# Windowed cross-attention: batch 0's shifted values copied inside the table, and two column copies moved to GpSimd

**Profiler page.** One profiled execution on the slowest core, in us unless ns is written; L12 is line 12 of the kernel. 1 busy time (PEld: TensorE's weight loads), 2 busy tenths in 40 slices (PEclk: granted clock), 3 DMA queues, 4 the chain that ended last, 5 costly groups with the idle time before them and its releaser, 6 DMA issues.

```text
span 121.5 us, 2719 instructions
## 1 busy us (share of the span) xinstructions
PE 115.1 (95%) x882; PEld 108.7 (89%) x882; DVE 99.9 (82%) x185; ACT 95.9 (79%) x237; POOL 87.1 (72%) x62
## 2 busy tenths in 40 slices
PE   6979999999999999999999999999999999999960
PEld 6868989979999999999999999999999999988840
DVE  2799699989887879979797869797979798897720
ACT  4469789899998979988989789898997989692310
POOL 3004992856659794979898949798989894949910
PEclk9999999999999999999999999999999999999997
DMA  2888334870656798579962665589672202020252
GB/s 62 217 342 267 89 90 119 192 309 7 260 170 179 175 242 286 166 186 216 351 192 89 206 217 162 159 210 329 220 245 80 86 0 86 0 86 5 86 201 77
DMA packets 11237, 20.24 MB, mean 167 GB/s; under 512 B 1600, under 2 KB 2880, under 8 KB 11216
## 3 DMA queue, kind: packets, MB, share of 16 engines
q1 hardware_dynamic: 10896, 19.57, 52.5%
q10 hardware_dynamic: 320, 0.43, 1.2%
HBM read 10.29 MB, written 4.19 MB: 119 GB/s over the span
## 4 chain that ended last, share of the span: by engine, by line
PE 83%; DVE 7%; POOL 2%; DMA 1%; issue 1%; ACT 1%; DVEq 0%; POOLq 0%
PE q_ps L1482 20%; PE o_ps L1482 15%; PE a_ps L1582 14%; PE v_ps L1552 9%; PE k_ps L1552 9%; PE kv_ps L1482 6%; POOL wv L609 2%; PE k_ps L1582 2%; DMA idx_sb<-idx_all 1%; PE kv_ps L1605 1%; PE kv_ps L1526 1%; PE o_ps L1502 1%; PE v_ps L1514 1%; DVE wq_hl L1077 1%; DVE table L1094 1%
## 5 line engine op out<-in xcount | busy, mean ns | idle before, releaser
L598 POOL TENSOR_TENSOR wv<-v_sb,w_sb 128x1536 f32<-128x1536 f32 x14 | 39.5, 2823 | 2.6 <-DVE w_sb L1182 1.7
L1192 DVE TENSOR_TENSOR prod<-k_ps,q_sb 128x768 f32<-128x768 f32 x32 | 30.6, 956 | 8.0 <-PE k_ps L1552 6.5
L588 POOL TENSOR_TENSOR xT_hl<-xT,xT_hl 128x512 fp32r<-128x512 f32 x16 | 20.6, 1290 | 22.1 <-ACT xT_hl L768 19.8
L1482 PE MATMUL q_ps<-wq_hl,xT_hl 128*128 128x256 f32 x192 | 26.1, 284 | 0.2 <-DVE wq_hl L1077 0.2
L1200 DVE TENSOR_REDUCE score<-prod 128x96 f32<-128x1536 f32 x15 | 26.2, 1744 | 0.0
L1482 PEld LDWEIGHTS q_ps<-wq_hl,xT_hl 128*128 128x128 f32 x192 | 24.4, 188 | 1.3 <-DVE wq_hl L1077 0.5
L801 ACT ACTIVATE v_sb<-v_ps 128x768 f32<-128x768 f32 x31 | 25.2, 813 | 0.1
L1582 PE MATMUL a_ps<-ident,wv 128*128 128x128 f32 x174 | 21.4, 273 | 0.0
L1482 PE MATMUL o_ps<-wo_hl,aT_hl 128*128 128x256 f32 x156 | 20.6, 281 | 0.0
L1482 PEld LDWEIGHTS o_ps<-wo_hl,aT_hl 128*128 128x128 f32 x156 | 19.4, 188 | 0.2
L1582 PEld LDWEIGHTS a_ps<-ident,wv 128*128 128x128 f32 x174 | 19.4, 141 | 0.1
(11 more groups left out here) (136 smaller groups left out, 148.7 us busy)
## 6 DMA issues: line engine op xcount, KB each, us to landing
xT<-x_cols SPq DMA_DIRECT2D x16, 256.0 KB, 3.9
x_sb<-x_rows SPq DMA_DIRECT2D x8, 512.0 KB, 5.1
out<-x_sb SPq DMA_DIRECT2D x15, 256.0 KB, 3.3
table<-kv_hi SPq DMA_DIRECT2D x12, 126.0 KB
table<-kv_lo SPq DMA_DIRECT2D x12, 126.0 KB
table<-kv_hi SPq DMA_DIRECT2D x9, 128.0 KB, 2.6
table<-kv_lo SPq DMA_DIRECT2D x9, 128.0 KB, 2.8
cT<-ctx_cols SPq DMA_DIRECT2D x1, 396.0 KB, 7.2
```

The source lines that it names most:

```text
L588: nc.gpsimd.tensor_tensor(xT_hl[:, g % 2, 1].rearrange("p s k t -> p (s k t)"), xT[:, g % 2].rearrange("p s k t -> p (s k t)"), xT_hl[:, g ...
L598: nc.gpsimd.tensor_tensor(wv[:, g % 2, :].rearrange("p (a d) -> p a d", d=HD), v_sb[:, g % 2, :].rearrange("p (a d) -> p a d", d=HD), w_sb ...
L1192: nc.vector.tensor_tensor(prod[:, s, :].rearrange("p (j d) -> p j d", j=WIN), k_win[:, 0:WIN * D].rearrange("p (j d) -> p j d", j=WIN), q_ ...
L1482: last = nc.tensor.matmul(to, columns[:, x, k, :], weights_hl[:, y, k, :], start=(n == 0 and k == 0), stop=(n == len(PARTS) - 1 and k == K ...
```

**Old kernel.**

| what | before |
|---|---|
| time, median of 3 runs | 125.04 us (123.42 to 126.04) |
| time of the profiled execution | 123.25 us |
| its span | 121.5 us |
| TensorE busy | 115.1 us (95%), 882 matmuls |
| VectorE busy | 99.9 us (82%) |
| ScalarE busy | 95.9 us (79%) |
| GpSimd busy | 87.1 us (72%) |
| mean granted TensorE clock | 0.994 |

**Task.**

```python
q = split(rmsnorm(x_tokens, gamma_q) @ Wq.T)          # B=8, T=512, D=256, 16 heads of 16
kn = rmsnorm(ctx, gamma_kv)
k = split(kn @ Wk.T); v = split(kn @ Wv.T)
mask = (jnp.abs(ctx_pos - ctx_index_per_token[:, :, None]) <= 1)[:, None]
scores = jnp.einsum('bhqd,bhkd->bhqk', q, k) / math.sqrt(hd)
w = jnp.where(mask, jnp.square(jax.nn.relu(scores)), 0.0)
denom = jnp.maximum(w.sum(-1, keepdims=True), EPS_DEN)
out = jnp.einsum('bhqk,bhkd->bhqd', w / denom, v)
return x_tokens + out.transpose(0, 2, 1, 3).reshape(B, T, D) @ Wo.T
```

**Patch.** In batch 0 the values of window position 1 are no longer projected. The row r of position 1 is the row r-1 of position 2, and its row 0 is row 1 of position 0, so four transfers (two for the high half, two for the low half) copy them inside the table once positions 0 and 2 are there, and the first gather of values waits for them. GpSimd rounds the columns of positions 1 and 2 and corrects those of position 2. On ScalarE, VectorE and SyncE some work changes its order: the weight roundings come earlier on ScalarE, each of the two query weight halves has its own count, the zero rows and the load of the columns of pair 2 come ahead of the four transfers, that of pair 3 behind them.

```diff
+                def place_first_values():
+                    for half in (0, BLK):
+                        if half == 0:
+                            sp.wait_ge(first_v_high, 1)
+                            sp.wait_ge(hi_ready, 1)
+                        else:
+                            sp.wait_ge(first_v_low, 1)
+                            sp.wait_ge(lo_ready, 1)
+                        sp.dma_start(table[half + 1:half + BLK, 0, 1, D:2 * D].bitcast(F32),
+                                     table[half:half + BLK - 1, 0, 2, D:2 * D].bitcast(F32)).then_inc(first_v_here, 16)
+                        sp.dma_start(table[half:half + 1, 0, 1, D:2 * D].bitcast(F32),
+                                     table[half + 1:half + 2, 0, 0, D:2 * D].bitcast(F32)).then_inc(first_v_here, 16)
...
-                for g in range(2):
-                    sp.wait_ge(cols_split, g + 1)
-                    load_columns(g + 2)
...
                 zero_rows()
+                sp.wait_ge(cols_split, 1)
+                load_columns(2)
+                place_first_values()
+                sp.wait_ge(cols_split, 2)
+                load_columns(3)
...
+                pool.wait_ge(ctx_first, 16)
+                for j in range(1, WIN):
+                    nc.gpsimd.tensor_copy(first_twice(0, j), first_rows(j)).then_inc(first_cT_high[j], 1)
+                pool.wait_ge(first_cT_high[2], 1)
+                nc.gpsimd.tensor_tensor(first_twice(1, 2), first_rows(2), first_twice(0, 2).bitcast(F32),
+                                        ALU.subtract).then_inc(first_cT_split[2], 1)
                 columns_low(0)
                 square_contexts()
                 columns_low(1)
+                square_edges()
                 split_wo()
...
-                for j in range(WIN):
-                    first_columns_high(j)
+                first_columns_high()
                 wkv_hi(0)
+                spread_columns(0)
+                wkv_hi(1)
                 ctx_sqrt(0, first_norms)
-                wkv_hi(1)
+                wq_hi(0)
                 context_root_square(0, first_norms)
                 columns_high(0)
-                wq_hi()
-                spread_columns(0)
+                wq_hi(1)
                 for j in range(WIN):
                     first_keys_high(j)
...
+                context_high(1)
                 columns_high(1)
                 first_values_high(0)
-                context_high(1)
-                first_values_high(1)
+                first_values_high(2)
                 columns_high(2)
-                first_values_high(2)
...
-                for j in range(WIN):
-                    first_columns_low(j)
+                first_columns_low(0)
+                first_columns_low(1)
+                wkv_low(0)
                 dve.wait_ge(squares_summed, 1)
                 ctx_variance(0, first_norms, k_win[0:ROWS, 0:(WIN + 1) * BLK:BLK])
                 norms = ctx_norms(0, first_norms, ROWS)
-                wkv_low(0)
+                wkv_low(1)
                 norms[0]()
-                wkv_low(1)
...
                 product(0, 0)
+                context_low(1, 1)
                 first_values_low(0)
-                context_low(1, 1)
+                first_values_low(2)
                 product(0, 1)
-                first_values_low(1)
-                first_values_low(2).then_inc(lo_ready, 1)
...
                 keys(0, 0)
                 first_products(first_values[0], 0, D, [0, 1, 2]).then_inc(first_v_ready, 1)
-                first_products(first_values[1], 1, D, [0, 1, 2]).then_inc(first_v_ready, 1)
+                first_products(first_values[2], 2, D, [0, 1, 2]).then_inc(kv_ready, 1)
                 keys(0, 1)
-                first_products(first_values[2], 2, D, [0, 1, 2]).then_inc(kv_ready, 1)
                 kv_project(1)
                 query(1)
                 keys(1, 0)
                 pe.wait_ge(lo_ready, 1)
+                pe.wait_ge(first_v_here, 64)
                 values(0, 0)
```

More of the change, by code:

```diff
@@ L196, in window_attention, with first_rows, first_twice @@
         first_hl = table[:, B, :, :].rearrange("p j n -> p (j n)").rearrange("p (x j k m) -> p x j k m", x=2, j=WIN, k=KC)
+        first_cT = cT[:, 0, :].rearrange("p (k r) -> p k r", k=KC)
+        def first_rows(j):
+            return first_cT[:, :, j:j + BLK].unsqueeze(2).to_broadcast([P, KC, 2, BLK])
+        def first_twice(x, j):
+            return first_hl[:, x, j, :, :].rearrange("p k (h r) -> p k h r", h=2)
         wo_last = c_rows[:, :, :].rearrange("p u d -> p (u d)")[:, 0:KC * D].rearrange("p (k n) -> p k n", k=KC)
         aT_last = xT
-        first_cT = cT[:, 0, :].rearrange("p (k r) -> p k r", k=KC)
         sq_mem = c_rows[:, :, :].rearrange("p u d -> p (u d)")
@@ L215, in window_attention @@
         first_keys = (a_ps[:, 0:D], o_ps[:, 0:D], kv_ps[:, 0:D])
-        first_values = (v_ps[:, 0, 0:D], v_ps[:, 1, 0:D], a_ps[:, D:2 * D])
+        first_values = {0: v_ps[:, 0, 0:D], 2: v_ps[:, 1, 0:D]}
         prior_banks = (a_ps, k_ps[:, 0, :])
@@ L309, in window_attention @@
         edge_here = sem("edge_here")
-        first_cT_high = sem("first_cT_high")
-        first_cT_split = sem("first_cT_split")
+        first_cT_high = [sem(f"first_cT_high{j}") for j in range(WIN)]
+        first_cT_split = [sem(f"first_cT_split{j}") for j in range(WIN)]
         first_k_ready = sem("first_k_ready")
@@ L316, in window_attention @@
         first_v_high = sem("first_v_high")
+        first_v_low = sem("first_v_low")
+        first_v_here = sem("first_v_here")
         cols_high = sem("cols_high")
@@ L581, in square_contexts, with square_edges @@
                     last.then_inc(cT_squared, 1)
+                def square_edges():
                     edges = edge_columns.unsqueeze(2).to_broadcast([P, KC, P // B, B])
@@ L701, in wkv_hi, with wq_hi @@
                                      scale=gkv_sb[:, k:k + 1]).then_inc(wkv_high, 1)
-            def wq_hi():
+            def wq_hi(k):
                 act.wait_ge(wq_here, 16)
-                for k in range(KC):
-                    last = nc.scalar.activation(wq_hl[:, 0, k, :], wq_raw[:, k, :], ACT.Copy, scale=gq_sb[:, k:k + 1])
-                last.then_inc(wq_high, 1)
+                nc.scalar.activation(wq_hl[:, 0, k, :], wq_raw[:, k, :], ACT.Copy, scale=gq_sb[:, k:k + 1]).then_inc(wq_high, 1)
             def near():
@@ L744, in kv_high, with first_columns_high @@
                                          scale=c_rms_all[0:rows, at:at + 1]).then_inc(hi_ready, 1)
[L746 to L750, removed]
+                def first_columns_high():
+                    nc.scalar.activation(first_twice(0, 0), first_rows(0), ACT.Copy).then_inc(first_cT_high[0], 1)
                 def first_keys_high(j):
@@ L758, in first_values_high @@
                 def first_values_high(j):
-                    act.wait_ge(*((kv_ready, 1) if j == WIN - 1 else (first_v_ready, j + 1)))
+                    act.wait_ge(*((first_v_ready, 1) if j == 0 else (kv_ready, 1)))
                     nc.scalar.activation(table[:, 0, j, D:2 * D], first_values[j], ACT.Copy,
                                          scale=first_rms[:, j:j + 1]).then_inc(
-                        hi_ready if j == WIN - 1 else first_v_high, 1)
+                        first_v_high if j == 0 else hi_ready, 1)
                 def columns_high(g):
@@ L978, in other @@
                 columns_high(1, 1, 16)
-                wq_hi()
+                for k in range(KC):
+                    wq_hi(k)
                 def square_tokens(b, i):
@@ L1075, in wq_low @@
             def wq_low(k):
-                dve.wait_ge(wq_high, 1)
+                dve.wait_ge(wq_high, k + 1)
                 nc.vector.scalar_tensor_tensor(wq_hl[:, 1, k, :], wq_raw[:, k, :], gq_sb[:, k:k + 1],
@@ L1092, in first_columns_low @@
                 def first_columns_low(j):
[L1093 to L1098, removed]
+                    dve.wait_ge(first_cT_high[j], 1)
+                    nc.vector.tensor_tensor(first_twice(1, j), first_rows(j), first_twice(0, j).bitcast(F32),
+                                            ALU.subtract).then_inc(first_cT_split[j], 1)
                 def first_keys_low(j):
@@ L1106, in first_values_low @@
                 def first_values_low(j):
-                    dve.wait_ge(*((hi_ready, 1) if j == WIN - 1 else (first_v_high, j + 1)))
-                    return nc.vector.scalar_tensor_tensor(
+                    dve.wait_ge(*((first_v_high, 1) if j == 0 else (hi_ready, 1)))
+                    nc.vector.scalar_tensor_tensor(
                         table[BLK:P, 0, j, D:2 * D], first_values[j][BLK:P, :], first_rms[BLK:P, j:j + 1],
-                        table[BLK:P, 0, j, D:2 * D].bitcast(F32), ALU.mult, ALU.subtract)
+                        table[BLK:P, 0, j, D:2 * D].bitcast(F32), ALU.mult, ALU.subtract).then_inc(
+                        first_v_low if j == 0 else lo_ready, 1)
```

(2 more changed lines are left out.)

**Forecast.** TensorE was taken to bound the kernel; 1.1 us gained before the first gather of values and 1.1 us waited there for transfers sum to zero, give or take 0.7 us: 124.9 us, range 123.5 to 126.2 us.

**After the run.** Run time went up by 2.2%.

The changed kernel is slower: 126.76 us (126.18 to 127.43, 4 runs) against 124.61 us (the three runs of the kernel before and one more), a ratio of 1.022 with a 95% interval of 1.016 to 1.027, so the loss is clear of the noise, but whether it is over 2% is not settled. The time lies outside the range that was given. The ratios here leave out executions over 1.5% above the fastest of their kernel, while the medians count all. TensorE does less, 113.6 us in 876 matmuls against 115.1 us in 882, but the span of the profiled execution went from 121.5 to 124.4 us: TensorE waits more.

A forecast was written before the change was run, and what follows sets the result against it.

The forecast's parts named there:

- The first query was to start near 10.9 us: Before the first gather: ScalarE rounds second-half weights at 6.85 instead of 7.79 us; about 0.45 of 0.9 us kept.
- GpSimd's copies were taken as free: Ahead of the first query: GpSimd takes two of three column copies from ScalarE; no cost was counted for this.
- The transfers were to land at 19.0 to 19.8 us: Before the first gather: fourth transfer issued near 17.0 us, gather starts near 19.3 us as before; 1.1 us waited.
- what the dropped projection saves: Before the first gather of values: one of three batch 0 value projections goes, about 0.7 us.
- What follows the first gather of values: After the gather at about 19.3 us: bound by TensorE and unchanged.
- The slower case: Fourth pair's column load queues behind the transfers; value copies and first weighing slip 0.5 to 1 us; about 126.5 us.
- A loss of over 2%: Whole kernel: slower by over 2%, chance 0.06; within 2% had 0.89, faster by over 2% 0.05.
- the two ideas: Before the first gather: one value projection dropped, about 0.7 us; column copies moved to GpSimd, about 0.45 us kept.

**Why the prediction was wrong.**

The prediction was 124.9 us, about as before, and the kernel took 126.76 us. The main cause of the measured 2.2% is the new order of work on ScalarE and VectorE, which sets instructions of VectorE beside a long one of GpSimd; no term of the prediction had it. With all added and moved work taken back and only the order left, the kernel was still 1.3% slower (1.007 to 1.020); with only the order taken back, and GpSimd's column work and the transfers kept, the loss fell from 2.2% to 0.5% (0.0 to 0.9%; by the medians over all executions, which spread more in that kernel, from 1.7% to 1.0%).

How the order costs time is in the rows. VectorE's corrections of the query weights read two tensors in SBUF, and so does its correction of batch 1's context. In every kernel of this case the first of the pair of weight corrections and the context's correction end 0.15 to 0.29 us behind GpSimd's 1.3 us correction of the columns, whenever they start; the other weight correction takes 0.47 us where GpSimd is done by then.

- In the old order GpSimd ran from 9.30 to 10.60 us. VectorE spent the first part of that time on the small steps of the norms, at 0.15 us each from 9.20 us on; the weight corrections began at 10.06 us and took 1.22 us for the pair.
- In the new order VectorE corrects the key and value weights ahead of the norms' first steps. ScalarE waits for these steps before it rounds the columns, so the columns, and with them GpSimd, come later, while the query weight corrections begin at nearly the same time. With the order alone changed, ScalarE rounded the columns at 9.21 us instead of 8.59 us, GpSimd ran from 9.90 to 11.18 us, and the pair began at 10.09 us and took 1.77 us. In the changed kernel all of it came about 0.5 us later still: GpSimd ran from 10.43 to 11.70 us, and the pair took 1.75 us.
- The correction of batch 1's context, moved ahead by one instruction, took 1.32 us instead of 0.64 us, and in the changed kernel TensorE waited 0.62 us for it.

One more instruction of GpSimd, whose result nobody uses, set beside the weight corrections of the old kernel, made the pair 2.23 us long. So it is GpSimd that lengthens them, and the order only decides when they meet. That kernel was 0.7% slower (0.2 to 1.1%).

- **The first query was to start near 10.9 us, 0.45 us early, since ScalarE rounds the weights sooner: this step failed.** ScalarE did round the second half earlier, at 6.73 us instead of 7.79 us, but the query started at 12.42 us, 1.08 us late. VectorE, not ScalarE, sets that start. The estimate took VectorE's durations from the old rows as if they were its own. But 0.35 us of the old 1.22 us was already waiting (0.826 us for the held one of the pair, 0.473 us for the other), and in the new order it was 0.88 us (1.352 less 0.471 us).
- **GpSimd's copies were taken as free; they were not.** Beside them VectorE's two instructions for the spread matrix took 0.94 and 0.80 us instead of 0.68 and 0.42 us, and with the copies back on ScalarE and VectorE the first query came at 11.95 us. But another part of this profile's 12.42 us is a load that landed 0.24 us later. With the copies on GpSimd and that load in time, in the kernel that projects position 1 again, the query came at 12.05 us, against 11.91 us with the copies back too, so the copies' own share of the delay is nearer to 0.1 us. What they cost in all is not pinned down: taking them back brought the loss from 2.2% to 1.1% with the transfers in place, and from 1.5% to 1.3% without.
- **The transfers were to land at 19.0 to 19.8 us and to eat up what the dropped projection saves: right in kind, late in time.** They landed at 20.44 us, 1.66 us after the last issue (the 2.8 us that the prediction took as the most is a median, of larger transfers), and the gather waited 0.3 us. The rounded high halves were there at 16.41 us instead of 15.0 us, and the sum left out that the low halves need VectorE's corrections, which ended at 17.92 us behind the held correction of the context. With the columns back on the other engines the kernel took 1.1% more than before with the transfers and 1.3% more without them, so no gain or loss of theirs shows there; the intervals leave room for about 1 us either way.
- **What follows the first gather of values was to stay unchanged: this failed too.** TensorE waited 0.85 us for the first keys of batch 1, whose rows' low halves left at 21.87 us instead of 20.37 us, one of the three issues taking 1.77 us. Most of the later start comes with the new order and not with the transfers, since these rows left at 21.51 us with the order alone changed. It is not enough for a wait: with the order back and the transfers kept they left at 22.05 us, were issued in 1.89 us, and TensorE did not wait. With the columns back the longest of the three issues took 1.31 us and the wait was 0.09 us. So the wait goes with the slow issue. That it was the landing of these rows is argued from the times, and why one issue took so long is open.
- **The slower case was named with 126.5 us, close to the measured 126.76 us, but for another reason,** the load of the fourth pair's columns holding up ScalarE. ScalarE's rounding of these columns waited 0.19 us for the load, so this is no hit. A loss of over 2% was given a chance of 0.06 because only the transfers were seen as a danger.

The Trainium skill, page "SBUF — State Buffer", section "Who interferes with whom", says that a VectorE instruction with two SBUF inputs and a GpSimd instruction that reads SBUF exclude each other for a whole instruction, the later one being blocked. The trace agrees in that the held corrections end 0.15 to 0.29 us behind GpSimd's whatever their start; but that is less than the 0.47 us that an unheld weight correction takes, so either a part of it runs beside GpSimd's or the recorded times are rough. The same section exempts instructions with at most one SBUF input outside certain fast modes, and VectorE's corrections of the first keys agree, which have PSUM for their other tensor: 0.49 to 0.50 us each in the changed kernel while GpSimd squared contexts from 11.95 to 13.98 us, and 0.49 us each before. Two inputs are not the whole story, though: VectorE's cast for the spread matrix has one tensor input, and in all four kernels where GpSimd subtracted columns beside it, it ended 0.28 us behind that subtraction and took 0.72 to 0.80 us instead of 0.42 us. What in the cast makes it so, no run here separates.

**What to carry to other kernels.**

Before an instruction is moved on VectorE or GpSimd, look at what the other of the two runs at that time. In this kernel an instruction of VectorE with two inputs in SBUF, and one cast, ended no sooner than 0.15 to 0.29 us behind the instruction of GpSimd that it met. So a long instruction of GpSimd is better set beside steps with an input in PSUM, as the steps of the norms are here. A duration in a profile can already contain such a hold; compare the shortest and the longest of the same shape. When a change moves work and also reorders it, run the order alone: here it cost 1.3%, more than the 0.5% of the two ideas that it came with.

**What else the runs showed of the hardware.**

In some executions TensorE ran at half its clock near the start, and this is not explained. In the profile of the changed kernel with the old order, the sums of squares took 1.25 us for 16 matmuls and ended early, TensorE then waited 1.96 us for ScalarE, and the granted clock went from 1.00 to 0.50, from 2.4 to 1.2 GHz, by 9 us. Its stretches from 8 to 13 us (length; busy us of TensorE, its loads, VectorE, ScalarE, GpSimd; granted clock; DMA share; GB/s):

```profile
8.00:9.00 1.00, 0.29 (x1) 0.29 (x2) 0.86 (x3) 0.91 (x4) 0.00 (x0) 0.91 1.04 420
9.00:10.00 1.00, 1.00 (x6) 1.00 (x6) 0.92 (x5) 1.00 (x3) 0.45 (x1) 0.50 1.03 355
10.00:11.00 1.00, 1.00 (x7) 1.00 (x6) 0.99 (x3) 0.57 (x2) 0.84 (x1) 0.50 1.14 348
11.00:12.00 1.00, 1.00 (x7) 1.00 (x7) 0.51 (x2) 0.00 (x0) 0.00 (x0) 0.50 0.55 180
12.00:13.00 1.00, 1.00 (x8) 0.96 (x8) 0.47 (x2) 0.98 (x3) 0.79 (x2) 0.88 0.02 6
```

The first key products took 1.14 us there against 0.74 us in the kernel before, and the query began 1.3 us after VectorE was done. In the kernel before TensorE waited 0.90 us ahead of these products and kept 1.00; in the old kernel with GpSimd's column work added it waited 1.34 us and kept it too. Of the changed kernel's four executions, one had a mean clock of 0.998 and a span of 124.4 us, three had 0.983 to 0.986 and 125.0 to 125.7 us, so the loss may in part be this. Such a mean (0.979 to 0.986) was seen in 10 of the 22 executions of the four kernels with GpSimd's column work, in none of the 8 of the two with the new order and without that work, and in 2 of the 30 of the kernel before that ran beside the experiments. So GpSimd's added work may bring it on. Against that, the old kernel with one late instruction added on GpSimd showed it in 4 of 12 executions, though that instruction comes after the clock has fallen. These runs do not settle it. The 1.3% of the order stand apart from it, since no execution of the kernel with the order alone had a low mean.
